# Expert outputs added into the residual rows by accumulating indirect transfers

## The edit

The residual rows x2 are stored to memory (`y_sum`) chunk by chunk in the cross block. The weight e / (1 + e) of every token is now worked out per chunk, before the chunk's rows are scattered, and travels as one more word behind the row (first choices use one minus it). The experts scale the gated product and the bias by the weight, and scatter with an accumulating indirect transfer into `y_sum`; each scatter waits until the one before it has landed. The last stage reads one row per token and normalises it in place; the diagonals, the matmuls and the addition of x2 are gone.

```diff
# cross block, VectorE
                 choose(nc, step, ro, c).then_inc(chosen, 1)
+                compare(nc, ro, c).then_inc(weighed, 1)
...
             def place_rows(c):
...
+                dve.wait_ge(weights_exp, c + 1)
+                weigh(nc, step, ro, x2_all, c)
                 wait_filled(dve, "rank", c, 0)
...
             make_tables()
-            nc.vector.tensor_tensor(difference, ro["top"][:, 1, :], ro["top"][:, 0, :], ALU.subtract).then_inc(weighed, 1)
             for u in W2_ADDED:
                 add_w2(u)
-            dve.wait_ge(weights_exp, 1)
-            step(nc.vector.tensor_scalar(difference, e2, 1.0, None, ALU.add))
-            step(nc.vector.reciprocal(ro["weights"][:, 0, :], difference))
-            step(nc.vector.tensor_tensor(ro["weights"][:, 1, :], e2, ro["weights"][:, 0, :], ALU.mult))
# its helpers
+def compare(nc, ro, c):
+    t = slice(c * TT, (c + 1) * TT)
+    return nc.vector.tensor_tensor(ro["gap"][:, :], ro["top"][:, 1, t], ro["top"][:, 0, t], ALU.subtract)
+
+def weigh(nc, step, ro, x2_all, c):
+    t = slice(c * TT, (c + 1) * TT)
+    step(nc.vector.tensor_scalar(ro["mix"][:, :], ro["e"][:, :], 1.0, None, ALU.add))
+    step(nc.vector.reciprocal(ro["mix"][:, :], ro["mix"][:, :]))
+    step(nc.vector.tensor_tensor(x2_all[:, t, D + 1], ro["e"][:, :], ro["mix"][:, :], ALU.mult))
# cross block, ScalarE
+            def exp_gap(c):
+                act.wait_ge(weighed, c + 1)
+                nc.scalar.activation(ro["e"][:, :], ro["gap"][:, :], ACT.Exp).then_inc(weights_exp, 1)
             for n in range(NCH):
...
                     exponentials(n, j)
+                    if n >= 2 and j == 1:
+                        exp_gap(n - 2)
...
             copy_x2(NCH - 1)
+            exp_gap(NCH - 2)
             copy_w2(1)
+            exp_gap(NCH - 1)
# cross block, SyncE: one store of 512 KB for each chunk, among the loads of weights
+            def keep_x2(c):
+                sp.wait_ge(normed2, TT * (c + 1))
+                store_x2(sp, io, x2_all, c, ro["x2_stored"])
# experts, GpSimd
             def scatter(s):
-                pool.wait_ge(numbered, s + 1)
+                pool.wait_ge(numbered, 2 * (s + 1))
                 pool.wait_ge(y_done, 1 + s + 1)
-                pool.indirect_dma_start(out=io["y_places"], out_offset=bass.IndirectOffsetOnAxis(place_of[:, s:s + 1], 0),
-                                        in_=y[s % 2][:, :], in_offset=None).then_inc(y_stored[s % 2], 16)
+                if s == 0:
+                    pool.wait_ge(ro["x2_stored"], 16 * NCH)
+                else:
+                    pool.wait_ge(y_stored[(s - 1) % 2], 16 * ((s - 1) // 2 + 1))
+                pool.indirect_dma_start(out=io["y_sum"], out_offset=bass.IndirectOffsetOnAxis(place_of[:, s:s + 1], 0),
+                                        in_=y[s % 2][:, :], in_offset=None, compute_op=ALU.add).then_inc(y_stored[s % 2], 16)
# experts, VectorE
-                nc.vector.tensor_tensor(place_of[:, s:s + 1], x[s % XRING][:, D:ROW], ro["choice_at"][:, s:s + 1],
-                                        ALU.add).then_inc(numbered, 1)
+                nc.vector.tensor_copy(place_of[:, s:s + 1], x[s % XRING][:, D:D + 1]).then_inc(numbered, 1)
+                nc.vector.tensor_scalar(weight_of[:, s:s + 1], x[s % XRING][:, D + 1:ROW], ro["sign"][:, s:s + 1],
+                                        ro["offset"][:, s:s + 1], ALU.mult, ALU.add).then_inc(numbered, 1)
...
-                nc.vector.tensor_tensor(g[i][:, :], h[i][:, 0, :], h[i][:, 1, :], ALU.mult).then_inc(g_done, 1)
+                dve.wait_ge(numbered, 2 * (s + 1))
+                nc.vector.scalar_tensor_tensor(out=g[i][:, :], in0=h[i][:, 0, :], scalar=weight_of[:, s:s + 1],
+                                               in1=h[i][:, 1, :], op0=ALU.mult, op1=ALU.mult).then_inc(g_done, 1)
...
-                nc.vector.tensor_tensor(y[i][:, :], ps_y[:, 0:D], b2[:, e, :], ALU.add).then_inc(y_done, 1)
+                nc.vector.scalar_tensor_tensor(out=y[i][:, :], in0=b2[:, e, :], scalar=weight_of[:, s:s + 1], in1=ps_y[:, 0:D],
+                                               op0=ALU.mult, op1=ALU.add).then_inc(y_done, 1)
# the last stage (combine, now finish): loads, and what VectorE does first; the statistics and the normalising stay
-                for n in range(2):
-                    rows = io["y_places"][n * T + c * CH:n * T + (c + 1) * CH, :]
-                    sp.dma_start(y[c][:, n, :, :], rows.rearrange("(t p) d -> p t d", p=P)).then_inc(loaded[c % RING], 16)
+                sp.dma_start(rows[c][:, :, :], io["y_sum"][c * CH:(c + 1) * CH, :].rearrange("(t p) d -> p t d", p=P)
+                             ).then_inc(loaded[c % RING], 16)
...
-                nc.vector.tensor_tensor(out[c % RING][:, :, :], ps[c % RING][:, :, :], x2_all[:, c * TT:(c + 1) * TT, 0:D],
-                                        ALU.add).then_inc(summed, 1)
```

More of the change, by code:

```diff
@@ L48 @@
 U32 = mybir.dt.uint32
-ROW = D + 1
+ROW = D + 2
 RANKS = 2 * E_
@@ L876, in routing_space @@
     return {
-        "logits": sb("logits", [P, NTT, E_]), "weights": sb("weights", [P, 2, NTT]), "top": sb("top", [P, 2, NTT]),
-        "row_of": sb("row_of", [P, NT], U32), "choice_at": sb("choice_at", [P, NT]), "tile_expert": sb("tile_expert", [1, NT], I32),
+        "logits": sb("logits", [P, NTT, E_]), "top": sb("top", [P, 2, NTT]),
+        "row_of": sb("row_of", [P, NT], U32), "sign": sb("sign", [P, NT]), "offset": sb("offset", [P, NT]),
+        "gap": sb("gap", [P, TT]), "e": sb("e", [P, TT]), "mix": sb("mix", [P, TT]),
+        "tile_expert": sb("tile_expert", [1, NT], I32),
         "region": sb("region", [P, RANKS]), "order": sb("order", [P, E_]), "tri": sb("tri", [P, P], BF16),
@@ L928, in choose, with store_x2 @@
     return last
+def compare(nc, ro, c):
[6 more added lines that the diff above has]
+    step(nc.vector.tensor_tensor(x2_all[:, t, D + 1], ro["e"][:, :], ro["mix"][:, :], ALU.mult))
+def store_x2(eng, io, x2_all, c, done):
+    eng.dma_start(io["y_sum"][c * CH:(c + 1) * CH, :].rearrange("(t p) d -> p t d", p=P),
+                  x2_all[:, c * TT:(c + 1) * TT, 0:D]).then_inc(done, 16)
 def rank(nc, ro, ps, c):
@@ L1003, in tabulate @@
     step(nc.vector.tensor_copy(ro["row_of"][:, :], sums[0]))
-    step(nc.vector.scalar_tensor_tensor(out=ro["choice_at"][:, :], in0=second, scalar=float(T), in1=valid, op0=ALU.mult,
-                                        op1=ALU.mult))
+    nc.vector.tensor_scalar(ro["sign"][:, :], second, 2.0, -1.0, ALU.mult, ALU.add)
+    step(nc.vector.tensor_scalar(ro["offset"][:, :], second, -1.0, 1.0, ALU.mult, ALU.add))
 def scatter_rows(nc, io, ro, x2_all, c, done):
@@ L1050, in cross_block @@
         dinv = den[:, :, :].rearrange("p b (t h) -> p (b t) h", h=H)
-        difference, e2 = ro["spread"][:, 0:2, :].rearrange("p a c -> p (a c)"), ro["spread"][:, 2:4, :].rearrange("p a c -> p (a c)")
         stats = [sb(f"stats{i}", [P, TT, 6]) for i in range(2)]
@@ L1126, in _ @@
             sp.dma_start(io["sorted"][2 * E_ * T:2 * E_ * T + 2 * P, :], io["dummies"]).then_inc(dummies_stored, 16)
+            sp.dma_start(io["y_sum"][T:T + 2 * P, :], io["zeros"]).then_inc(dummies_stored, 16)
+            def keep_x2(c):
+                sp.wait_ge(normed2, TT * (c + 1))
+                store_x2(sp, io, x2_all, c, ro["x2_stored"])
             load_piece(0)
@@ L1140, in _ @@
                 load_piece(2 * n - 3)
+                if n >= 5:
+                    keep_x2(n - 5)
             wait_filled(sp, "project", NCH - 2, 1)
@@ L1149, in _ @@
             sp.wait_ge(masked, TT * NCH)
+            keep_x2(3)
+            keep_x2(4)
             wait_filled(sp, "q", NCH - 1, KT - 1)
@@ L1154, in _ @@
             load_piece(15)
+            keep_x2(5)
             sp.wait_ge(l_filled, LOW + PAIRS * NCH)
@@ L1164, in _ @@
             load_bias(7)
+            keep_x2(6)
+            keep_x2(7)
             sp.wait_ge(b13_loaded, 16 * E_)
-            sp.wait_ge(dummies_stored, 16)
+            sp.wait_ge(dummies_stored, 32)
         @block.tensor
@@ L1438, in _ @@
                     copy_w2(u)
-            act.wait_ge(weighed, 1)
-            nc.scalar.activation(e2, difference, ACT.Exp).then_inc(weights_exp, 1)
         @block.vector
@@ L1811, in _ @@
                 sp.wait_ge(chunk_done, 1 + NCH)
+                sp.wait_ge(ro["x2_stored"], 16 * NCH)
+                sp.dma_start(io["y_sum"][0:T, :].rearrange("(t p) d -> p t d", p=P), x2_all[:, :, 0:D]).then_inc(saved, 16)
+                sp.wait_ge(saved, 32)
                 sp.dma_start(big[:, :], io["saved"]).then_inc(saved, 16)
-                sp.wait_ge(saved, 32)
+                sp.wait_ge(saved, 48)
         @block.tensor
@@ L2058, in _ @@
                     choose(nc, route_step, ro, c).then_inc(chosen, 1)
+                    compare(nc, ro, c).then_inc(weighed, 1)
+                    dve.wait_ge(weights_exp, NCH + c + 1)
```

(63 more changed lines are left out.)

## What the kernel has to compute

```python
x = _layernorm(x + attn(x))
x = _layernorm(x + xattn(x, ctx))            # called x2 below
# the experts
scores = softmax(xf @ Wg.T)                  # (tokens, 8)
w, idx = top_k(scores, 2); w = w / w.sum(-1, keepdims=True)
y_e = (silu(xf W1_e + b1_e) * (xf W3_e + b3_e)) W2_e + b2_e    # low-rank terms merged into the weights
y = sum over the two chosen experts of w_e * y_e
x = _layernorm(x + y)                        # the output
```

## Where the time went without the edit

| what | before |
|---|---|
| median of 3 runs | 1424.82 us (1420.15 to 1428.04) |
| the profiled execution: its own time, its span | 1421.66 us, 1419.9 us |
| PE / DVE / ACT / POOL busy, share of the span | 93% / 61% / 59% / 50% |
| granted TensorE clock, mean | 0.956 |
| 940 to 1340 us (experts): PE busy | 394.41 of 400 us |
| 1380 to 1400 us (last stage): DMA share, rate | 1.09, 351 GB/s |
| reads of `y_places` by the last stage | 16 of 512 KB, 8.9 us from issue to landing (median) |

### One profiled run, no edit

One profiled execution on the slowest core, in us unless ns is written; L12 is line 12 of the kernel. 1 busy time (PEld: TensorE's weight loads), 2 busy tenths in 40 slices (PEclk: granted clock), 3 DMA queues, 4 the chain that ended last, 5 costly groups with the idle time before them and its releaser, 6 DMA issues. The chain is left out here.

```text
span 1419.9 us, 19346 instructions
## 1 busy us (share of the span) xinstructions
PE 1321.8 (93%) x6367; PEld 581.8 (41%) x6367; DVE 868.2 (61%) x1410; ACT 831.3 (59%) x1011; POOL 715.8 (50%) x507
## 2 busy tenths in 40 slices
PE   8988999999999999996999999659999999999966
PEld 3443222222222222222344544426666666666645
DVE  3443788888888888884168785734444444444426
ACT  4544899999999999994655555112222222222237
POOL 2232677777777777773255877422333333333313
PEclk9998899999999999998799998779999999999988
DMA  6598444495557444524344445611111111111147
GB/s 221 159 334 259 174 69 68 82 253 81 81 130 181 68 68 81 92 48 135 107 133 125 142 143 175 201 62 41 46 45 49 45 47 48 45 42 48 42 142 232
DMA packets 108043, 161.31 MB, mean 114 GB/s; under 512 B 29457, under 2 KB 69302, under 8 KB 107638
## 3 DMA queue, kind: packets, MB, share of 16 engines
q1 hardware_dynamic: 97936, 132.87, 36.6%
q0 software_dynamic: 9888, 27.08, 5.8%
q10 hardware_dynamic: 118, 0.05, 0.0%
HBM read 111.96 MB, written 48.27 MB: 113 GB/s over the span
## 5 line engine op out<-in xcount | busy, mean ns | idle before, releaser
L676 DVE TENSOR_TENSOR sa_probs<-sa_sum,sa_strips 128x1024 f32<-128x1024 f32 x352 | 413.1, 1218 | 74.3 <-PE sa_sum L631 70.0
L718 POOL TENSOR_TENSOR sa_probs<-sa_probs,sa_factors 128x1024 f32<-128x1024 f32 x160 | 381.0, 2381 | 134.3 <-ACT sa_probs L694 134.3
L700 ACT ACTIVATE sa_probs<-sa_probs 128x1024 f32<-128x1024 f32 (+1 forms) x256 | 341.2, 1374 | 0.3 <-DVE sa_probs L676 0.3
L645 PE MATMUL sa_o<-sa_probs,sa_v 128*17 128x512 f32 x2048 | 270.3, 600 | 1.1 <-POOL sa_probs L718 0.6
L2217 PE MATMUL xp_ps_h<-big,arena 128*128 x568 | 257.9, 597 | 1.2 <-ACT arena L2268 1.1
L631 PE MATMUL sa_sum<-sa_q,sa_k 97*128 97x512 bf16 x704 | 199.2, 387 | 6.2 <-PEq L134 4.4
L2268 ACT ACTIVATE arena<-xp_ps_x 128x256 f32<-128x256 f32 x71 | 27.2, 383 | 296.1 <-PE xp_ps_x L2209 296.1
L2190 POOL DMA_INDIRECT y_places<-stage,xp_place_of x71 | 69.8, 983 | 255.0 <-DVE stage L2319 255.0
L694 ACT ACTIVATE sa_probs<-sa_factor 128x1024 f32<-128x1024 f32 x160 | 163.2, 1020 | 29.0 <-PE sa_factor L631 29.0
L2217 PEld LDWEIGHTS xp_ps_h<-big,arena 128*128 128x128 f32 x568 | 108.6, 192 | 108.9 <-issue 105.4
L631 PEld LDWEIGHTS sa_sum<-sa_q,sa_k 97*128 97x128 bf16 x704 | 48.5, 98 | 251.2 <-DVE sa_probs L676 195.2
(11 more groups left out here) (234 smaller groups left out, 1469.3 us busy)
## 6 DMA issues: line engine op xcount, KB each, us to landing
sa_q<-qstack SPq DMA_DIRECT2D x96, 128.0 KB
sa_k<-kstack SPq DMA_DIRECT2D x96, 128.0 KB
sa_strips<-line SPq DMA_DIRECT2D x3, 3840.0 KB, 16.5
oT<-sa_o_out SPq DMA_DIRECT2D x32, 256.0 KB, 2.3
co_y<-y_places SPq DMA_DIRECT2D x16, 512.0 KB, 8.9
kstack<-qp_parts SPq DMA_DIRECT2D x48, 128.0 KB, 3.7
qstack<-qp_parts SPq DMA_DIRECT2D x48, 128.0 KB
sa_factors<-factor_line SPq DMA_DIRECT2D x3, 1920.0 KB, 20.6
```

What stands on the lines that cost most here:

```text
L645: last = nc.tensor.matmul(ps_o[n % 2][32 * h:32 * h + VW, :], v[m % 2][:, jt, VW * h:VW * (h + 1)], probs[s % RING][:, h, :], start=(jt == ...
L676: nc.vector.tensor_tensor(probs[s % RING][:, 2 * half:2 * half + 2, :], ps_sum[sums_before(s, half) % 2][:, :, :], strips[hg % 2][:, 2 * h ...
L700: nc.scalar.activation(probs[s % RING][:, 0:heads, :], probs[s % RING][:, 0:heads, :], ACT.Exp, scale=0.25).then_inc(exp_done, 1)
L718: nc.gpsimd.tensor_tensor(probs[s % RING][:, 2:4, :], probs[s % RING][:, 2:4, :], factors[hg % 2][:, :, c1 - CH:c1][:, :, ::-1], ALU.mult) ...
```

## Forecast, written ahead of the run

The prediction took TensorE to bound the experts, and a chain of transfers, statistics and normalising to bound the last stage. Its terms, -20 + 4 + 4 = -12 us, gave 1412 us, range 1400 to 1424.

## Measured

The kernel now needs 1.0% less time.

The changed kernel took 1405.76 us in the median of 10 runs (1403.86 to 1419.84), the kernel before 1421.39 us in 10 runs of its own (1415.36 to 1430.57). The ratio is 0.9899 with a 95% interval of 0.9869 to 0.9928: by it the change is 14.4 us faster, at least 10.2 and at most 18.6 (the two medians lie 15.6 us apart).

What follows compares the result with a forecast made beforehand.

Steps and rivals of the forecast that it cites:

- The last stage: Last stage, first load to last normalising: 26.5 us where 46.3 us passed, with half the reads, no matmul and no addition; saves 20 us.
- The tail of the experts: End of the experts: the last few tiles follow each other faster and queue, some 4 us later into the last stage.
- the queue that the forecast named: Last few expert tiles: their accumulating scatters, taken to land after 4 us, wait for one another; some 4 us.
- The cross block: Cross block: small VectorE operations, an exponential VectorE waits for and 4 MB of stores among weight loads; 4 us charged in all.
- The forecast's concrete step: End of the cross block: the last chunk's exponential stands behind ScalarE's copy, so its placing starts about 2 us later.
- The sum: Whole kernel: -20 us last stage, +4 us experts' end, +4 us cross block, together -12 us, so 1412 us.
- The way to a slower kernel: Experts: accumulating scatters landing at 8 us would pace the tiles instead of TensorE; slower by over 0.5% had chance 0.15.
- The price put on that way: Experts, scatter landing at 8 us: about 2.5 us more for each of 71 tiles, some 1590 us for the kernel.

## Review

### Why the prediction was right

**The main cause.** The kernel became 14.4 us faster (10.2 to 18.6) because its last stage fell from 49.7 us to 27.8 us, and because less than half of these 21.9 us was given back: 5 us at the end of the experts, and some 5 us in the cross block, this last by the kernel's time alone.

**The last stage: 20 us forecast, 21.9 measured.** The forecast took 4.5 us to the first data, 5.9 us for the first chunk and 2.3 us for each of seven more, since only ScalarE's normalising would be left as a pace. Measured were 4.07 us, 5.9 us and 2.06 us; VectorE's statistics kept the same 2.06 us, so ScalarE is not the only limit that is left. It did not say whether the dropped work or the halved reads would give the gain. The runs do. On the old stage, halving the reads alone saves 3.5 us (46.2 us), because the old work, then 3.45 to 4.3 us a chunk, is slower than the transfers. Dropping the work but reading the old bytes saves 11.2 us (38.5 us), because then the transfers, 3.06 us for the 1 MB of a chunk, set the pace. Only both together bring 2.06 us. Within the work, with the reads halved: putting VectorE's addition back costs 9.8 us (37.6 us); the matmuls with one set of diagonals bring the stage to 45.4 us, 7.8 us more, mostly since the first addition has to wait for the first chunk's matmuls (10.7 us after the first load, without them 4.06); spreading the other diagonals on ScalarE adds a net 0.8 us (46.2 us), 2.1 us in the late chunks less 1.3 us by which the first chunk's matmuls ended sooner at a higher granted clock. Each of these lengths is one trace, and the shares hold for this order of steps.

**The tail of the experts: 4 us forecast, 5.0 measured.** The forecast took 4 us for the landing of an accumulating scatter, an estimate from the 2.4 us of a plain one, and let only the last tiles queue. The landing was 3.8 us. With a tile every 5.8 us, 69 of 71 scatters did not wait for the one before; the last two, whose rows came 2.9 us apart, waited 3.0 and 2.9 us. From the last result rows on VectorE to the first load of the last stage it took 10.4 us in place of 5.4; with a plain scatter and no wait in the changed kernel it took 5.5 us again, and the kernel was 0.9837 of the one before. So the 5 us belong to the accumulation with its wait, and not to the scaling on VectorE: some 3 us are the queue that the forecast named, and 1.9 us the slower issue and landing of the last scatter itself.

**The cross block: 4 us charged, 5.1 us measured (1.4 to 8.7).** The traces before and after say nothing here: the experts start at 944.3 us in both, but the changed kernel's trace had the full clock from 700 to 725 us where the other had 0.91 of it, and was 3.4 us ahead before the new work began; another trace with the old cross block, of the kernel with halved reads, had the same lead and started its experts later, at 945.3 us. With the cross block's part alone in the old kernel, the time was 1.0036 of that of the kernel before (1.0010 to 1.0061), and at equal mean clock some 3.0 us longer. So a cost of the forecast's size is shown, and its place is not. The forecast's concrete step, the last chunk's placing 2 us later behind ScalarE's copy, did happen (VectorE idle for 2.03 us), but the trace speaks against its being the cost: the last scatter of sorted rows still started 7.6 us before the flag that VectorE writes last in the block and after which the experts begin. The agreement of this term is in part luck.

**The sum.** -21.9 + 5.0 + 5.1 = -11.8 us by the parts, -12 us by the forecast, -14.4 us (-18.6 to -10.2) by the runs; both sums lie in the interval. That the sum by the parts meets the forecast so closely is luck: the last stage came out 1.9 us better than forecast, the other two terms 2.1 us worse together. The time came out at 1405.76 us where 1412 us was forecast; about 3.4 us of that gap come from the kernel before, whose ten runs have a median of 1421.39 us where the forecast started from 1424.82 us of three runs.

**The way to a slower kernel** was a landing of 8 us, which would have paced the tiles. It did not happen: the landing took 3.8 us, scatters that waited for each other started 4.4 to 4.6 us apart, and both are under the 5.8 us of a tile; from 965 to 1355 us TensorE is busy all 390 us with the accumulating scatter as with the plain one. The price put on that way does not follow from its own numbers: 8 us less the 5.73 us of a tile is 2.3 us, not 2.5, and over 71 tiles from 1412 us gives some 1573 us, not 1590.

### What to carry to other kernels

Where transfers and work per block take nearly the same time, as here 3.06 us against 3.45, taking away one of them gives only part of the gain, here 3.5 us or 11.2 us of 21.9; count what each of the next limits would be before you drop the first. The slower transfer with a wait of its own was free here while it landed within the period of the loop that feeds it (3.8 us in 5.8), and was paid at the loop's end, where the period was 2.9 us. And before two traces are compared stage by stage, compare the granted clock of the stretches ahead: here 3.4 us of lead came with it, and the lead did not last.

### What the runs showed of the hardware

An indirect scatter of 128 rows of 1 KB with accumulation costs GpSimd 1.58 us to issue (0.98 plain) and lands in 3.8 us (2.4 plain). It also makes more packets. The line of the software queue in the changed kernel (packets, MB, share of 16 engines):

```profile
q0 software_dynamic: 16704, 27.15, 10.0%
```

and with the plain scatter in its place:

```profile
q0 software_dynamic: 9888, 27.15, 5.9%
```

That is 96 more packets for each of the 71 scatters, at the same bytes.

The granted clock of one and the same code differs from run to run: of the traces of the kernel before, of the one with halved reads and of the one with a single set of diagonals, which all have the old cross block, two had a mean of 0.91 and 0.92 of 2.4 GHz from 700 to 725 us and reached the first chunk's addition at 725.9 and 725.4 us, and one had 1.00 and reached it at 722.3 us.

In the old last stage TensorE, idle for some 10 us before, begins the first chunk's 16 matmuls at 0.50 of 2.4 GHz, which is the lower level of 1.2 GHz; they took 5.3 us (halved reads) and 6.8 us (halved reads, one set of diagonals), and 3.72 us for a late chunk at the full clock. The changed kernel has no matmuls there.
